# A causal-attention block between two mixture-of-experts FFNs: tiles of the second FFN worked on between the chunks of the attention, softmax sums handled by halves

## The edit

Six tiles of the second FFN are begun, and five finished, between the chunks of the attention (windows of 18 chunks from chunk 47 of 144 on, with norm, transposes and routing of a tile in the window before its own), in one PSUM bank, psX, with two buffers for the first products. Both halves of the queries share the other bank for the values' products; the chunks are in another order for it, and the second half of one chunk waits for the copy of the first half. Silu is written by tanh beside the attention. The scores of the two tiles of a chunk are formed together, their four row groups in turn. Softmax sums are written, inverted and read back for each half of a batch; the stacks, values and heads are loaded at other points of the order. The end, tiles 6 and 7 and the rest of tile 5, is written out in place of a loop of steps.

```diff
-AHEAD = 6
-BEFORE = ATT_TILES - RING
+AHEAD = 3
 TOP = 5
 STACK_IN = 16 * 9
 CHUNKS_OF = [
     [(0, 0, 512, 0)],
-    [(0, 512, 512, 0)],
     [(1, 128, 384, 0), (3, 384, 128, 384)],
     [(2, 256, 256, 0), (6, 768, 256, 256)],
+    [(0, 512, 512, 0)],
     [(1, 512, 512, 0)],
     [(2, 512, 512, 0)],
     [(3, 512, 512, 0)],
     [(4, 512, 512, 0)],
     [(5, 640, 384, 0), (7, 896, 128, 384)],
 ]
+CYCLES = len(CHUNKS_OF)
 DIAGONAL = {c: [at for kb, q, n, at in parts if q == 128 * kb] for c, parts in enumerate(CHUNKS_OF)
             if any(q == 128 * kb for kb, q, n, at in parts)}
 MASKED = 2 * len(DIAGONAL)
-HALF_DONE = 3
-SUMMED_AFTER = {2 * c + 7: c for c in range(len(CHUNKS_OF))}
+HALF_DONE = 2
+WINDOW = 2 * CYCLES
+FIRST = 47
+LAST = 5
+FIRST_UP = {0: 0, 2: 1, 4: 2, 6: 3, 8: 4}
+SECOND_UP = {1: 0, 3: 1, 5: 2, 7: 3, 9: 4}
+DOWN = {11: 0, 12: 1, 13: 2, 14: 3, 15: 4}
+GATE = 3
+PROJECT, TRANSPOSE, ROUTE = 10, 16, 17
+def window(g):
+    return (g - FIRST) // WINDOW, (g - FIRST) % WINDOW
...
+        gb_c = [vst[:, :, :, :, :].rearrange("p s j g c -> p s (j g c)"),
+                turn_t[:, :, :].rearrange("p a (b t) -> p (a b) t", t=TILE)]
+        hb_c, hg_c = rhl[:, :, :].bitcast(F32), sb("hg_c", [P, CHUNKS, TILE])
+        first_c = [xn2[:, :, :].rearrange("p j d -> p (j d)"), x2f[:, :]]
...
-        psO = ps[:, 6:8, :]
+        psO, psX = ps[:, 6, :], ps[:, 7, :]
...
+            def stacks_of(n):
+                sp.wait_ge(s_ready, (n - 1) * ATT_TILES)
+                stack_in(n // SETS, n % SETS, n % 2, att_in[n % 2])
+                maxima_in(n // SETS, n % SETS, n % 2, att_in[n % 2])
+            def values_of(n):
+                sp.wait_ge(probs_free, round_done(n - 2))
+                values_in(n // SETS, n % SETS, n % 2)
...
+            def by_partition(array, b, h):
+                return array[b, :, h * TILE:(h + 1) * TILE].rearrange("h (a q) -> h a q", q=P // 2)
+            def sums_in(b, h):
+                sp.wait_ge(o_out[h], (b + 1) * (80 * SETS))
+                sp.dma_start(sums, by_partition(l_d, b, h)).then_inc(l_in, 16)
...
+            for g in range(3, ROUNDS * CYCLES):
+                n, c = g // CYCLES, g % CYCLES
+                t, s = window(g)
+                if c == 0:
+                    if n + 1 < ROUNDS:
+                        values_of(n + 1)
+                    sums_out(n - 1, 1)
+                    if n % SETS == 0:
+                        sums_in(n // SETS - 1, 1)
+                if c == 3:
+                    sums_out(n, 0)
+                    if n % SETS == SETS - 1:
+                        sums_in(n // SETS, 0)
+                if c == 7 and n % SETS == SETS - 1:
+                    inverses_out(n // SETS, 0)
+                if c == 8 and n % SETS == SETS - 1:
+                    heads_in(sp, n // SETS * 2, 0, n // SETS)
+                if c == 4 and n % SETS == 0 and n > 0:
+                    inverses_out(n // SETS - 1, 1)
+                if c == 0 and n % SETS == 1 and n > SETS:
+                    heads_in(sp, n // SETS * 2 - 1, 1, n // SETS - 1)
+                if s == GATE + 1 and 0 <= t <= LAST:
+                    gates_out(C, t, t % 2, t > 1)
+                if c == CYCLES - AHEAD and n + 2 < ROUNDS:
+                    stacks_of(n + 2)
+                if s == WINDOW - 2 and 0 <= t < LAST:
+                    store(t)
...
+            def tanh(t, c):
+                n, o = t * CHUNKS + c, (t * CHUNKS + c) % 2
+                act.wait_ge(first_copied, n + 1)
+                if counted(n - 1):
+                    act.wait_ge(u_ready, n - 1)
+                act.activation(tb[:, o, :], first_c[o], ACT.Tanh, scale=0.5).then_inc(C.silu, 1)
...
-            for i in range(ROUNDS // 2):
-                for u in range(2):
-                    for k in range(ATT_TILES):
-                        w = i * (2 * ATT_TILES) + (u * ATT_TILES + k)
-                        act.wait_ge(s_ready, w + 1)
-                        act.wait_ge(probs_free, w + 1)
-                        act.activation(pr[:, k % PROBS, :], psS[k % RING], ACT.Exp, scale=SCALE).then_inc(exp_done, 1)
...
+            def exponentials(w):
+                act.wait_ge(s_ready, w + 1)
+                act.wait_ge(probs_free, w + 1)
+                act.activation(pr[:, w % PROBS, :], psS[w % RING], ACT.Exp, scale=SCALE).then_inc(exp_done, 1)
+            def behind_second(g):
+                t, s = window(g)
+                if s in FIRST_UP and 0 <= t <= LAST:
+                    tanh(t, FIRST_UP[s])
+                if s == GATE and 0 <= t <= LAST:
+                    gates_T(C, t, psX)
+                if s == TRANSPOSE and -1 <= t < LAST:
+                    high_copy(t + 1, (t + 1) % 2)
+            def behind_third(g):
+                t, s = window(g)
+                if s == ROUTE and -1 <= t < LAST:
                     gap(C, t + 1)
-                if there(0):
-                    silu(C, t, p, 2)
-                    silu(C, t, p, 3)
-                    silu(C, t, p, 4)
-                if there(1) and there(0):
-                    gates_T(C, t + 1)
-            tile_steps(step_c)
+            for w in range(2 * AHEAD + 1):
+                exponentials(w)
+            for g in range(ROUNDS * CYCLES):
+                if 2 * (g + AHEAD) + 1 < ROUNDS * ATT_TILES:
+                    exponentials(2 * (g + AHEAD) + 1)
+                behind_second(g)
+                if 2 * (g + AHEAD) + 2 < ROUNDS * ATT_TILES:
+                    exponentials(2 * (g + AHEAD) + 2)
+                behind_third(g)
...
+            def copy_first(t, c):
+                n, o = t * CHUNKS + c, (t * CHUNKS + c) % 2
+                dve.wait_ge(first_up, n + 1)
+                if counted(n - 1):
+                    dve.wait_ge(C.silu, n - 1)
+                dve.tensor_copy(first_c[o], psX).then_inc(first_copied, 1)
+            def hidden_beside(t, c):
+                n, o = t * CHUNKS + c, (t * CHUNKS + c) % 2
+                dve.wait_ge(C.silu, n + 1)
+                dve.scalar_tensor_tensor(out=first_c[o], in0=tb[:, o, :], scalar=1.0, in1=first_c[o],
+                                         op0=ALU.add, op1=ALU.mult).then_inc(u_ready, 1)
+                dve.wait_ge(u_ready, n + 1)
+                dve.wait_ge(C.up, n + 1)
+                if c < ROUTED:
+                    if counted(t):
+                        dve.wait_ge(C.gated, (t - 1) * ROUTED + (c + 1))
+                    dst = C.hb[:, c, :]
+                else:
+                    if counted(t):
+                        dve.wait_ge(C.down, t * CHUNKS)
+                    dst = C.hg[:, c, :]
+                dve.scalar_tensor_tensor(out=dst, in0=first_c[o], scalar=0.25 if c < ROUTED else 0.5, in1=psX,
...
+            for g in range(ROUNDS * CYCLES):
+                n, c = g // CYCLES, g % CYCLES
+                t, s = window(g)
+                if c == 0 and n > 0:
+                    half_out(n - 1, 1)
+                if c == 3:
+                    half_out(n, 0)
+                if 0 <= t <= LAST:
+                    if s in FIRST_UP:
+                        copy_first(t, FIRST_UP[s])
+                    if s in SECOND_UP:
+                        hidden_beside(t, SECOND_UP[s])
+                    if s == 1:
+                        gates(C, t)
+                if 0 <= t < LAST and s == 15:
+                    residual_beside(t)
+                if -1 <= t < LAST:
+                    if s == PROJECT:
+                        add_attention(t + 1, psX)
+                        front_moments(C, t + 1)
+                    if s == 13:
+                        norm_beside(t + 1)
+                    if s == TRANSPOSE:
+                        copy_tokens(t + 1)
+                    if s == ROUTE:
+                        top_two(C, t + 1, psX)
...
-            def scores(w, k, p, tile):
-                c, u = tile // 2, tile % 2
-                pe.wait_ge(exp_done, w + 1)
-                for kb, q, n, at in widened(CHUNKS_OF[c]):
+            def chunk_scores(q):
+                n, p, w = q // CYCLES, q // CYCLES % 2, 2 * q
+                if q % CYCLES == 0:
+                    pe.wait_ge(att_in[p], (n // 2 + 1) * STACK_IN)
+                pe.wait_ge(exp_done, w + 2)
+                for kb, at_q, n_q, at in widened(CHUNKS_OF[q % CYCLES]):
                     for h in range(2):
-                        rows = slice(32 * (2 * u + h), 32 * (2 * u + h) + 32)
-                        ins = pe.matmul(psS[k % RING][:, h * TILE + at:h * TILE + at + n],
-                                        kst[rows, p, kb * P:(kb + 1) * P], qst[rows, p, q:q + n], start=True, stop=True)
-                ins.then_inc(s_ready, 1)
...
+            def chunk_scores(q):
+                n, p, w = q // CYCLES, q // CYCLES % 2, 2 * q
+                if q % CYCLES == 0:
+                    pe.wait_ge(att_in[p], (n // 2 + 1) * STACK_IN)
+                pe.wait_ge(exp_done, w + 2)
```

(260 more changed lines are left out.)

225 lines of the change are left out of this document (78 added, 147 removed).

## The computation

```python
_layernorm = lambda x: (x - mean(x)) / sqrt(var(x) + 1e-5)

def ffn(x, router_w, router_b, r_w1, r_w3, r_w2, s_w1, s_w3, s_w2):   # D 128, hidden 64, 8 routed + 2 shared experts
    logits = x @ router_w + router_b
    gates = softmax(logits with all but the top 2 set to -inf)
    expert = lambda w1, w3, w2: (silu(x @ w1) * (x @ w3)) @ w2
    return sum_e gates[:, e] * expert(routed e) + sum_s expert(shared s)

def attn(x, w_qkv, w_o, log_scale):                                  # 16 heads of 8
    q, k, v = split(x @ w_qkv)
    q, k = rotate(q), rotate(k)                                      # angle: pos * inv_freq * exp(log_scale)
    return softmax(causal(q k^T / sqrt(8))) v @ w_o

# x: (4, 1024, 128) float32
x = x + 0.5 * ffn(_layernorm(x))
x = x + attn(_layernorm(x))
x = x + 0.5 * ffn(_layernorm(x))
```

## Where the time went without the edit

| stretch, us | PE busy | DVE busy | ACT busy | POOL busy | granted PE clock |
|---|---|---|---|---|---|
| 0 to 230 (first FFN, start of the attention) | 183.20 | 135.53 | 120.90 | 139.78 | 0.93 |
| 300 to 350 (attention) | 50.00 | 4.15 | 50.00 | 18.36 | 1.00 |
| 450 to 480 (its end at 465) | 23.75 | 9.44 | 22.18 | 11.56 | 0.92 |
| 520 to 540 (second FFN) | 18.53 | 11.73 | 7.03 | 13.09 | 1.00 |
| 580 to 600 | 16.18 | 8.23 | 4.59 | 9.14 | 0.95 |
| whole span | 539.15 | 232.02 | 405.36 | 296.49 | 0.958 |

### One profiled run, no edit

One profiled execution on the slowest core, in us unless ns is written; L12 is line 12 of the kernel. 1 busy time (PEld: TensorE's weight loads), 2 busy tenths in 40 slices (PEclk: granted clock), 3 DMA queues, 4 the chain that ended last, 5 costly groups with the idle time before them and its releaser, 6 DMA issues.

```text
span 608.4 us, 10884 instructions
## 1 busy us (share of the span) xinstructions
PE 539.1 (89%) x3890; PEld 331.3 (54%) x3890; DVE 232.0 (38%) x706; ACT 405.4 (67%) x619; POOL 296.5 (49%) x453
## 2 busy tenths in 40 slices
PE   2679999988765899999999999999998698998895
PEld 2467878877653333333333333333334587777785
DVE  5749888857445000001000010001003465655451
ACT  3446545454341999999999999999996444443321
POOL 6475977868561233333333333333344255555433
PEclk9989999999996699999999999999999699999898
DMA  8332666657579233333333332333411444444342
GB/s 231 78 67 47 195 168 187 200 185 207 148 223 351 79 99 98 99 96 79 85 99 92 87 90 81 98 102 102 117 29 44 109 119 122 116 115 114 76 98 51
DMA packets 43337, 72.78 MB, mean 120 GB/s; under 512 B 8208, under 2 KB 16272, under 8 KB 43280
## 3 DMA queue, kind: packets, MB, share of 16 engines
q1 hardware_dynamic: 41552, 68.92, 41.1%
q10 hardware_dynamic: 1728, 3.15, 1.6%
HBM read 45.83 MB, written 26.21 MB: 118 GB/s over the span
## 4 chain that ended last, share of the span: by engine, by line
PE 50%; DMA 17%; POOL 14%; issue 10%; SPq 4%; DVE 3%; ACT 2%; ACTq 0%; POOLq 0%; DVEq 0%
PE ps L1431 23%; PE ps L1412 19%; DMA pr<-g_d 9%; POOL pr L591 6%; PE ps L1286 4%; DMA g_d<-gT 4%; POOL rl L624 2%; DMA qs_d<-rh 2%; POOL rot L615 2%; DMA ks_d<-rl 1%; SPq L342 1%; SPq L370 1%; POOL rstd L569 1%; PE ps L1235 1%; PE ps L1234 1%
## 5 line engine op out<-in xcount | busy, mean ns | idle before, releaser
L874 ACT ACTIVATE pr<-ps 128x1024 f32<-128x1024 f32 x288 | 264.4, 1527 | 2.3 <-PE ps L1412 2.3
L700 POOL TENSOR_SCALAR_AFFINE_SELECT pr<-pr 128x256 f32<-128x256 f32 (+1 forms) x224 | 95.6, 441 | 164.3 <-ACT pr L874 157.5
L1431 PE MATMUL ps<-pr,vv 128*32 128x512 f32 (+3 forms) x1536 | 155.2, 500 | 1.4 <-POOL pr L700 1.4
L1412 PE MATMUL ps<-qst,kst 32*128 32x512 f32 (+2 forms) x768 | 131.3, 431 | 6.9 <-ACT pr L874 4.5
L1412 PEld LDWEIGHTS ps<-qst,kst 32*128 32x128 f32 x768 | 64.2, 187 | 124.7 <-ACT pr L874 92.3
L1286 PE MATMUL ps<-w,pr 128*128 128x128 f32 x640 | 86.1, 283 | 31.6 <-POOL pr L591 31.6
L772 ACT ACTIVATE tu<-ps 128x512 f32<-128x512 f32 x80 | 47.4, 593 | 85.4 <-PE ps L1239 84.5
L1286 PEld LDWEIGHTS ps<-w,pr 128*128 128x128 f32 x640 | 81.2, 197 | 40.5 <-issue 27.3
L591 POOL TENSOR_TENSOR pr<-pr 128x512 f32<-128x512 f32 x64 | 82.1, 1298 | 42.0 <-issue 21.1
L981 DVE SCALAR_TENSOR_TENSOR pr<-tu,ps 128x512 f32<-128x512 f32 x80 | 54.8, 686 | 74.2 <-ACT tu L772 74.1
L1174 DVE COPY half<-ps 128x512 f32<-128x512 f32 x16 | 11.1, 692 | 138.7 <-PE ps L1431 138.7
(11 more groups left out here) (131 smaller groups left out, 588.5 us busy)
## 6 DMA issues: line engine op xcount, KB each, us to landing
pr<-g_d SPq DMA_DIRECT2D x32, 512.0 KB, 6.6
v_d<-vst SPq DMA_DIRECT2D x32, 256.0 KB, 3.3
vv<-v_d SPq DMA_DIRECT2D x16, 512.0 KB, 3.3
qst<-qs_d SPq DMA_DIRECT2D x64, 96.0 KB
kst<-ks_d SPq DMA_DIRECT2D x64, 96.0 KB
qs_d<-rh SPq DMA_DIRECT2D x16, 256.0 KB, 3.5
ks_d<-rh SPq DMA_DIRECT2D x16, 256.0 KB, 3.7
qs_d<-rl SPq DMA_DIRECT2D x8, 256.0 KB, 2.9
```

The lines of the kernel that those rows point to most:

```text
L700: ins = pool.affine_select(out=blocks, in_=blocks, compare_op=ALU.is_ge, fill=0.0, base=0, pattern=[[0, blocks.shape[1]], [1, P]], channel ...
L874: act.activation(pr[:, k % PROBS, :], psS[k % RING], ACT.Exp, scale=SCALE).then_inc(exp_done, 1)
L1412: ins = pe.matmul(psS[k % RING][:, h * TILE + at:h * TILE + at + n], kst[rows, p, kb * P:(kb + 1) * P], qst[rows, p, q:q + n], start=True, ...
L1431: ins = pe.matmul(psO[32 * g:32 * g + 32, h, q - h * TILE:q - h * TILE + w], vv[:, p, kb, g, :], pr[:, (2 * c + g // 2) % PROBS, x:x + w], ...
```

## Expected

The prediction took the attention to be bound by ScalarE's exponentials, with room on TensorE. 610 us plus 40 in the attention minus 88 at the end gave 562; a few us for stalls made 567, range 550 to 592.

## On the chip

Change in run time: +1.1%.

| | before | changed | ratio |
|---|---|---|---|
| median of the runs, us | 610.14 | 616.55 | 1.0107 (95% interval 1.0079 to 1.0134) |
| span of the profiled execution, us | 608.4 | 618.7 | |
| first exponential starts, us | 198.4 | 200.8 | |
| first exponential to last, starts, us | 265.6 | 347.0 | |
| from the last exponential's start to the last instruction's start, us | 144.3 | 70.9 | |

The kernel is 1.1% slower. In the profiled executions the end shrank by 73 us, the attention grew by 81, and the stage ahead of both took 2 us more. The profiled execution of the changed kernel took 620.61 us, 4 us over its median, so its trace shows a little more loss than the medians do.

A forecast was written before the change was run, and what follows sets the result against it.

The forecast's parts named there:

- TensorE has room in the attention of the kernel before: Attention: weight loads for the scores wait 65.5 us for ScalarE, so TensorE needs at most about 1.23 us of a chunk's 1.8.
- the 1.37 that the forecast took as an estimate: Attention: TensorE's us per chunk, 18 in a window, estimated because the new order lets four row groups of scores run together.
- a window, 40 us forecast: 18 attention chunks with FFN work: TensorE 39 us, ScalarE 37, nearly balanced; with waits 40 us where 33 stood.
- a long row of full-array matmuls: Second FFN behind the attention: six products 1.47 us, a down projection 0.89; five of each counted for a window.
- waits through the one shared PSUM bank: Attention: late products or copies stall ScalarE; if a window costs 58 us, attention grows some 130 us, kernel about 650 us.
- the end, 55 us forecast: Behind the attention: two tiles, the rest of the sixth and a norm, routing and gate broadcast chain, about 55 us for 143.
- 5.5 tiles at the steady pace of 15.6 us: Second FFN: five tiles and most of a sixth go beside the exponentials, so at most 86 us leave the end.
- attention 304 us forecast: Attention: 39 chunks at 1.84 us, 8 at 2.1 and 97 at 2.22, together 304 us, 40 more than before.
- 88 us less at the end: Behind the attention: the reduction taken in the sum 610 + 40 - 88 = 562, about 55 us in place of 143.
- 40 more in the attention: Attention: the growth taken in the sum 610 + 40 - 88 = 562, for an attention of 304 us.
- 5 us for stalls: Whole kernel: a few us added for stalls to the sum of 562, giving the forecast of 567 us.

## Afterwards

### Why the prediction was wrong

The prediction was 567 us, 40 us less than before; the kernel took 616.55 us, 6.4 us more than the 610.14 of the kernel before (ratio 1.0107, 1.0079 to 1.0134).

**The main cause of the measured outcome.** Each FFN tile moved into the attention has a window of 18 chunks, and in these windows TensorE sets the pace. A window took 44.5 to 45.0 us where 18 chunks took 33.0, so an FFN tile costs about 11.5 us there, three quarters of the 15.6 that it cost behind the attention. What was left of the gain was lost to three late loads of the attention's heads. The traces account for it: first to last exponential went from 265.6 to 347.0 us (+81), the end from 144.3 to 70.9 (-73), and 2 us more ahead of both are not the change's. With only the inverses of the softmax sums and the heads asked for earlier, ahead of the gate broadcast, the kernel took 599.0 us beside 605.63 of the kernel before, ratio 0.9878 (0.9826 to 0.9929): about 14 us better than the change as made, and faster than before. So the late loads turned a gain of 1.2% into a loss of 1.1%; the price of the FFN work on TensorE, and an end longer than forecast, made the gain 1.2% and not 7%.

**Step missed, with luck in the size: TensorE has room in the attention of the kernel before.** The forecast read this from 65.5 us in which the weight loads for the scores waited for ScalarE, and concluded that TensorE needs at most 1.23 us of a chunk's 1.8. The matmuls' starts in the kernel before say otherwise:

```profile
404.95 1.07 PE L1431 MATMUL ps<-pr,vv 128*32 128x512 f32 x8
...
405.95 0.18 PEld L1412 LDWEIGHTS ps<-qst,kst 32*128 32x128 f32 x2 [0.84 <-ACT pr L874]
405.95 0.91 PE L1412 MATMUL ps<-qst,kst 32*128 32x512 f32 x4
...
406.79 1.07 PE L1431 MATMUL ps<-pr,vv 128*32 128x384 f32 x16
...
407.79 0.91 PE L1412 MATMUL ps<-qst,kst 32*128 32x512 f32 x4
```

The values (L1431) take 1.00 us to the start of the scores (L1412), the scores of a chunk 0.84 to the next values, together the 1.84 of the chunk. While the weight loads wait 0.84 us for ScalarE, the matmuls of the values still run. With FFN work between them and the two tiles' scores formed apart, where TensorE sets the pace, the same pieces take 0.43 + 0.43 + 1.00 us: TensorE had no room to speak of. A wait of its weight loads is not idle time of its matmuls. In the kernel with the early heads the same row still shows 39.9 us from 290 to 540 us, where TensorE has no room either: a product added to each row there lengthened a window by 2.0 us of the 2.3 that ten products take:

```profile
PEld ps L1555 <- ACT pr L922: 39.9, 57, 0.8
```

The room came from the change itself, which forms the scores of four row groups at once: 0.43 us for a chunk, so 0.43 + 1.00 = 1.43 us for scores and values, near the 1.37 that the forecast took as an estimate. With the tiles formed apart the kernel took 36 us more (windows of 51.5 us in the mean). The Trainium skill, "TensorE: Matmul & The Clock Gate", section "The mechanism" of its Part 3, says that matmuls of different row groups run side by side. The trace agrees: the four start 3 to 4 ns apart, and four row groups take the same 0.43 us as two.

**Term mis-sized: a window, 40 us forecast, 44.5 to 45.0 measured.** This is the step that the rest hangs on. In the changed kernel's window from 389.8 to 434.8 us TensorE's work, each piece from its start to the start of the next, adds up so:

| us of TensorE in a window | forecast | measured |
|---|---|---|
| scores and values of 18 chunks | 24.66 | 27.62 |
| ten rows of three products | 7.35 | 8.94 |
| five down projections | 4.45 | 5.44 |
| transposes, routing, gates, projection | 2.30 | 2.95 |
| sum | 38.76 | 44.95 |

Waits are within the measured pieces. The forecast took 40 us for its sum and some waits.

The forecast priced the FFN work by a long row of full-array matmuls, 1.47 us for six products and 0.89 for a down projection. Beside the attention each piece lies alone between scores (32 rows) and values (32 columns): three products take 0.89 us, not 0.735, and a down projection 1.09, not 0.89. Of the 3.0 us more for scores and values 1.1 are 18 x 0.06; the rest are waits and chunks whose scores are eight matmuls and not four. One product more in each row, in the kernel with the early heads, added 2.0 us a window, 0.2 each, so TensorE's sequence is the limit. Inside a row a product keeps its 0.23 us; the extra price lies at the two ends of the row, where the kind of work changes. The Trainium skill, "TensorEngine Tiling (Array Packing)", section "Key Properties", says that changing the tiling mode drains TensorE. It fits the extra 0.15 to 0.2 us of each visit; no run here changes the mode alone. The forecast named waits through the one shared PSUM bank as the danger, but with tanh cut to a quarter of its columns a window was only 0.4 us shorter. The three windows without a late load took 44.8 us in the mean; five times 4.8 us are 24 us of the miss.

**Step missed: the loads of the heads.** The forecast gave no time to them. The write of the inverses was issued behind 1 MB of gate broadcast (two of 512 KB) and the stack loads. SyncE spent 6.5 us on issuing these, and could go on to the heads only 6.18 us behind the write's issue; with the same write ahead of them it was 1.85 us. GpSimd and then TensorE waited: two windows of 53.0 and 51.9 us beside 45.0, 15 us, and TensorE idle for 6.5 us at the end (557.2 to 563.7 us). Each time the clock granted to TensorE fell to its lower level (1.2 GHz) before it went on. The Trainium skill, "DMA: Bandwidth & Descriptors", section "Two DMAs through the same engine are not ordered", says that within one queue of a DMA engine the descriptors start in order; the 6.18 and 1.85 us are what one would see by that rule.

**Term mis-sized: the end, 55 us forecast, 70.9 measured.** With two tiles and a rest left there is little to fill the chains of routing, gate broadcast and gating. In the changed kernel TensorE is idle 6.5 us for the heads of tile 6 (counted above as the third late load) and 5.8 us for the gates of tile 7 (601 to 607 us). With the heads early the end was still 68.9 us: the gates of tile 5 came late instead, 6.7 us. The forecast let the end shrink by 88 us, 5.5 tiles at the steady pace of 15.6 us, which holds only while the next tiles overlap.

The sum, in the terms of the forecast: attention 304 us forecast and 347 measured. Of these 43 us, 24 are the price of the windows, 15 the late heads, 3 the start and the first 47 chunks (whose rounds of nine took 16.9 us where they took 16.5), and 1 the chunks behind the last window. The end is 16 more. The direction turned because a gain of 43 us was the difference of two large terms, 88 us less at the end and 40 more in the attention, with 5 us for stalls, and both came out worse than forecast. Without the late loads the direction was right, but 599.0 us is still far from 567.

### What to carry to other kernels

Work that fills the gaps of another stage is priced by what it costs there, each small piece with its change of tile shape, and the stage may then be paced by another engine. So add up one whole cycle of that engine, start to start, before and after; a wait of its weight loads does not show room. Where a gain is the difference of two large terms, look for what could make both worse before trusting the sign. And look at the order in which DMAs are issued: a write of 32 KB that the next step waits for, put behind 1 MB of broadcast and the stack loads, cost some 14 us here. Moving it ahead also delays what stood ahead of it, so look at who waits for that.

### What the runs showed of the hardware that was not expected

- Full-array matmuls between row- and column-tiled ones cost 0.15 to 0.2 us more per visit than in a long row: 0.89 us for three products in place of 0.735, 1.09 for a down projection in place of 0.89. A fourth product inside the row added its 0.23 us only.
- TensorE's weight loads can wait for ScalarE by the record (65.5 us in 210 in the kernel before) while its matmuls follow each other without room: 0.84 us of scores and 1.00 of values in a chunk of 1.84.
- Four 512-column score matmuls of four row groups and two of two take the same 0.43 us.
- An exponential over 128 x 1024 has a median duration of 1026 ns in the changed kernel and 1587 ns in the kernel before, though before they follow each other every 0.915 us: where ScalarE never waits, the recorded durations overlap and say nothing of the pace.
- In each of the three pauses of TensorE that waited for the heads (5.9 to 6.5 us) the granted clock fell to its lower level, 1.2 GHz, before TensorE went on: eight 128-column matmuls took 2.04 us in place of 1.16, and the granted clock was 0.50 from 372.7 to 379.5 us.
